# A transformer block with routed experts: GpSimd waits for each pair of indirect DMAs before it issues the next

## The chip, the cores and the metric

One core of a Trainium2 chip runs the whole kernel. The metric is the time of one execution on the device in microseconds (us). The kernel before was timed in three runs: 1318.27, 1317.21 and 1313.71 us, median 1317.21. TensorE is called PE in the rows, VectorE DVE, ScalarE ACT, GpSimd POOL and SyncE SP; the queue of a sequencer that issues DMAs has a q behind its name (SPq).

## The reference

`x` is 16 sequences of 512 tokens with 128 features, all float32. It is normalised, and attention with 16 heads of 8 and a mixture of 8 experts, of which each token takes its best 2, both read the normalised rows:

```python
gate_weights = softmax(x @ gate_w + gate_b)
topk_vals, topk_idx = top_k(gate_weights, 2)
h = gelu(x @ w1 + b1)                      # per expert, 128 -> 256
h = gelu(h @ w2 + b2)                      # 256 -> 256
expert_out = h @ w3 + b3                   # 256 -> 128
ffn = sum(topk_vals[..., None] * take(expert_out, topk_idx))
...
xn = layernorm(x)
out = x + attention(xn) + ffn
```

## The kernel before, in words

**Stages.** A setup normalises all 16 x 512 rows into `xn` (128 partitions x 64 tiles x 128), computes the gate, and lets POOL (`route()`, L447) work out for every token and each of its two picks a slot in a list that is sorted by expert: `slots`. Then follow 16 batches, one per sequence, each with the attention of its sequence. Batches 0 to 3 scatter the rows of `xn` into `xs_d` ("slot_rows" in HBM) by `slots`; batches 4 to 9 also run the experts, 12 tiles of 256 slots each, from `xs_d` into `ys_d` ("slot_outs"); batches 10 to 15 gather the expert rows of all 16 sequences back and combine them with the attention's result.

**Scatter and gather.** One indirect DMA moves one row of 128 features for each of 128 partitions (64 KB), by a column of `slots`. `scatter(g)` issues 8 of them, for the 4 token tiles of sequence g and 2 picks each; each of batches 0 to 3 calls it four times, 32 DMAs. `gather(g)` issues 8 DMAs into the buffer `gathered[g % 2]`; which sequences are gathered in which batch is in `COMBINED` (L228): three in batches 10, 11 and 15, two in 12 to 14, and the last after the loop. `gather(g)` waits with `s_comb` until the combine of sequence g - 2 has freed its buffer.

**Queues.** There is no scheduler: each engine runs the instructions in the order written, and waits on semaphores. POOL's order in a batch (`body`, L520) is: scatter or gather; the add of the bias `bo_s` to `xres` (L538); `split(b + 3)` (L412), which cuts q and k of the sequence three batches ahead into three bf16 parts each, once ACT has written them (`s_qf`, `s_kf`); from batch 1 to 3 the scatter also waits for `s_res`, the end of the last batch on DVE. SP writes the parts to HBM ("stack_rows") and reads them back in another shape into `qstack` and `kstack`.

**Attention in a batch.** 16 units (`u`): TensorE computes the scores of 4 heads x 128 keys (L839), ACT their exponentials into `probs` (L626), and TensorE multiplies with the values (L665, `pv_unit`). Beside it TensorE computes plain scores of the next batch (L653), whose row maxima DVE takes (L903, 64 in a batch) and splits (L909). Behind the units stand short serial steps, ending with `wo`: DVE adds attention and `xres` into `xn[b]` in place (L944) and counts up `s_res`.

**Who waits for the scatter and the gather.** `wo` on DVE waits for `s_xb` (the add, L538) and in batches 0 to 3 for `s_scat` of all DMAs up to its batch, because it overwrites the rows that they read. The first `pv_unit` of the next batch waits for `s_res`. Batch 4's loads of `xs_d` wait for all 128 scatters. `combine(g)` on DVE (L1045, 8 instructions) waits for all 8 DMAs of the gather; in batches 10 to 14 the first is placed from unit 5 of the batch, the second from unit 10, a third behind `v_proj`, all between the maxima.

The functions of POOL that the change touches:

Of the kernel before, what the change touches and what calls it, by code (L numbers as in the profile page):

```python
# [24 lines left out]
CH = SEQ // P  # L25
# [20 lines left out]
def build_block_kernel(nc, x, wq, wk, wv, wo, bq, bk, bv, bo, gate_w, gate_b, wall, ident, tri, iota, prio, out):  # L46

    with ExitStack() as ctx:
# [3 lines left out]
        def sem(name):  # L52
            return ctx.enter_context(nc.semaphore(name))
# [116 lines left out]
        s_scat = sem("s_scat")  # L170
# [5 lines left out]
        s_gath = [sem(f"s_gath{i}") for i in range(2)]  # L176
# [234 lines left out]
        def _(pool):  # L411
# [73 lines left out]
            def scatter(g):  # L485

                for t in range(CH * g, CH * (g + 1)):
                    for k in range(2):
                        pool.indirect_dma_start(  # L489
                            out=xs_d, out_offset=bass.IndirectOffsetOnAxis(ap=slots[:, k, t:t + 1], axis=0),  # L490
                            in_=xn[:, t, :], in_offset=None).then_inc(s_scat, 16)

            def gather(g):

                if g >= 2:
                    pool.wait_ge(s_comb, g - 1)
                for k in range(2):
                    for c in range(CH):
                        t = CH * g + c
                        pool.indirect_dma_start(  # L500
                            out=gathered[g % 2][:, CH * k + c, :], out_offset=None, in_=ys_d,
                            in_offset=bass.IndirectOffsetOnAxis(ap=slots[:, k, t:t + 1], axis=0)) \
                            .then_inc(s_gath[g % 2], 16)
# [16 lines left out]
            def body(b, i, par, moe):  # L520
                if isinstance(b, int) and b < MOE0:
                    if b == 0:
                        route()
                        pool.wait_ge(s_slots, 1)
                        pool.wait_ge(s_zero, 16 * ETILES * SLOT // CLEAR)
                        pool.wait_ge(s_xn, LN_GROUPS)
                    else:
                        pool.wait_ge(s_res, AHEAD + b)
                    for g in range(4 * b, 4 * b + 4):
                        scatter(g)  # L530
                for g in combined(b):
                    if g == 0:

                        for i in range(XBUFS):
                            pool.wait_ge(s_yst[i], 16 * AHEAD + 16 * ETILES // XBUFS)
                    gather(g)
                pool.wait_ge(s_xres, 16 * (b + 1))
                pool.tensor_tensor(xres[:, :, :], xres[:, :, :], bo_s[:, None, :].to_broadcast([P, CH, D]),  # L538
                                   ALU.add).then_inc(s_xb, 1)
                if has_qk(b):  # L540
                    split(b + 3)


            pool.wait_ge(s_const, CONSTANTS)
            batches(pool, body, loop_first=False)
            gather(NB - 1)


# [590 lines left out]
```

## Time and profile before

| | |
|---|---|
| median of 3 runs | 1317.21 us (1313.71 to 1318.27) |
| span of the profiled execution | 1566.8 us |
| time of the profiled execution around its span | not given; the span stands for it |
| busy share | PE 82%, DVE 56%, ACT 47%, POOL 27% |
| mean granted TensorE clock | 0.848 of full speed |
| indirect DMAs | 128 scatter (122.9 us of POOL), 128 gather (121.3 us) |
| chain that ended last | PE 70%, DVE 13%, issue 7%, another core or an unknown queue 7% |

The profile is that of one execution, which took 250 us more than the runs. Times in rows are counted from the span's start. A row of the timeline has the start, the time taken, engine, line, operation, output <- input, and in brackets how long the engine sat idle before it and what ended that; "issue" is waiting that the profile shows no cause for, "remote" a release from outside what it shows. The DMA instruction on POOL is the writing of descriptors, not the transfer.

### The profile page before, as it was taken

The page shows a single profiled execution, that of the slowest core. Times are in us where ns is not written, and L with a number is a line of the kernel's source. Part 1 is how long each engine was busy: PE and PEld are TensorE (multiplying, and loading weights), DVE is VectorE, ACT ScalarE, POOL GpSimd, SP SyncE. Part 2 cuts the span into 40 slices and gives each one's busy share as a digit, 9 for nine tenths or more (in the row PEclk, how much of TensorE's full clock was granted, in tenths as well). Part 3 has the DMA queues.
Part 4 walks back from the last instruction along what each step waited for, and adds up shares of the span by engine and source line. Part 5 has one row for each costly group of instructions (what it writes and reads, how often), then busy time and mean ns, then how long its engine had stood idle before and what let it go on. Part 6 is the DMA issues. An engine that isn't in the chain of part 4 may idle for free.

```text
span 1566.8 us, 21294 instructions
## 1 busy us (share of the span) xinstructions
PE 1292.2 (82%) x6562; PEld 576.2 (37%) x6562; DVE 884.1 (56%) x1746; ACT 730.0 (47%) x971; POOL 423.0 (27%) x444
## 2 busy tenths in 40 slices
PE   3567492938779999999999999999785987888977
PEld 1211130302213483662855826738322222313221
DVE  6995371726547728338266274482474766757821
ACT  2203251515436647546466465564452444534644
POOL 6328436071542100100101001001325241432340
PEclk9755695968869999989999989999787786959986
DMA  7842132241414456454663554547424241422020
GB/s 263 250 167 61 46 111 78 56 141 38 143 46 131 133 182 204 130 170 116 180 204 84 169 178 130 186 117 203 133 51 146 65 136 41 143 55 74 21 70 14
DMA packets 137212, 190.59 MB, mean 122 GB/s; under 512 B 13536, under 2 KB 107488, under 8 KB 137056
## 3 DMA queue, kind: packets, MB, share of 16 engines
q1 hardware_dynamic: 128912, 172.46, 36.6%
q0 software_dynamic: 8192, 16.79, 3.6%
q8 instruction: 55, 0.90, 0.2%
q14 instruction: 53, 0.43, 0.1%
HBM read 111.87 MB, written 73.92 MB: 119 GB/s over the span
## 4 chain that ended last, share of the span: by engine, by line
PE 70%; DVE 13%; issue 7%; another core or an unknown queue 7%; ACT 1%; DMA 1%; SPq 0%; POOL 0%; DVEq 0%; ACTq 0%
PE psV L665 16%; PE psS L839 14%; PE psM L653 11%; PE psS L743 8%; DVE mx L903 6%; PE psX L653 5%; PE psS L753 4%; PE psS L733 4%; DVE xn L896 1%; PE psS L706 1%; DVE w_e L1045 1%; PE psS L725 1%; PE psM L694 1%; ACT probs L626 1%
## 5 line engine op out<-in xcount | busy, mean ns | idle before, releaser
L626 ACT ACTIVATE probs<-psS 128x1024 f32<-128x1024 f32 x512 | 500.6, 1022 | 464.4 <-PE psS L839 294.8
L903 DVE TENSOR_REDUCE mx<-psM 128x1 f32<-128x512 f32 x688 | 452.4, 684 | 210.6 <-PE psM L653 88.9
L653 PE MATMUL psM<-kstack,qstack 72*128 72x512 bf16 x688 | 282.0, 432 | 122.2 <-DVE mx L903 100.1
L839 PE MATMUL psS<-qstack,kstack 75*128 75x512 bf16 x1024 | 346.2, 428 | 15.6 <-issue 5.3
L665 PE MATMUL psV<-probs,v_s 128*32 128x512 f32 x2048 | 319.2, 700 | 0.7 <-ACT ot L631 0.4
L903 DVE TENSOR_REDUCE mx<-psX 128x1 f32<-128x512 f32 x336 | 229.6, 683 | 103.2 <-issue 33.3
L653 PEld LDWEIGHTS psM<-kstack,qstack 72*128 72x128 bf16 x688 | 64.2, 102 | 374.4 <-DVE mx L903 262.4
L653 PE MATMUL psX<-kstack,qstack 72*128 72x512 bf16 x336 | 144.6, 430 | 59.7 <-DVE mx L903 43.2
L580 ACT ACTIVATE h<-psS,w_e 128x256 f32<-128x256 f32 x288 | 120.7, 470 | 154.0 <-PE psS L743 152.3
L500 POOL DMA_INDIRECT w_e<-slot_outs,slots x128 | 121.3, 947 | 204.2 <-DVE w_e L1045 125.2
L839 PEld LDWEIGHTS psS<-qstack,kstack 75*128 75x128 bf16 x1024 | 105.4, 106 | 163.5 <-issue 47.4
L421 POOL TENSOR_SCALAR parts<-qk_f 128x512 bf16<-128x512 f32 x28 | 17.4, 621 | 500.0 <-issue 246.6
L743 PE MATMUL psS<-h,w_e 128*128 128x256 f32 x576 | 136.2, 379 | 0.0
L489 POOL DMA_INDIRECT slot_rows<-xn,slots x128 | 122.9, 960 | 42.1 <-issue 40.6
L949 DVE COPY xT<-psS 128x256 f32<-128x256 f32 x72 | 30.6, 425 | 166.3 <-PE psS L725 166.3
L743 PEld LDWEIGHTS psS<-h,w_e 128*128 128x128 f32 x576 | 104.2, 190 | 14.2 <-ACT h L580 3.0
L538 POOL TENSOR_TENSOR xres<-xres,bo_s 128x512 f32<-128x512 f32 x16 | 20.4, 1273 | 288.4 <-DMA xres<-in_x 288.3
L653 PEld LDWEIGHTS psX<-kstack,qstack 72*128 72x128 bf16 x336 | 34.2, 102 | 173.8 <-DVE mx L903 110.6
L665 PEld LDWEIGHTS psV<-probs,v_s 128*32 128x32 f32 x2048 | 42.8, 115 | 115.5 <-issue 89.6
L753 PE MATMUL psS<-w_e,h 128*128 128x128 f32 x576 | 80.2, 282 | 0.2
L733 PE MATMUL psS<-xT,w_e 128*128 128x256 f32 x288 | 74.3, 380 | 0.0
L753 PEld LDWEIGHTS psS<-w_e,h 128*128 128x128 f32 x576 | 69.8, 191 | 4.3 <-ACT h L580 1.4
(148 smaller groups left out, 842.1 us busy)
## 6 DMA issues: line engine op xcount, KB each, us to landing
w_e<-in_wall SPq DMA_DIRECT2D x72, 578.0 KB, 4.0
stack_rows<-parts SPq DMA_DIRECT2D x84, 384.0 KB
qstack<-stack_rows SPq DMA_DIRECT2D x64, 288.0 KB
kstack<-stack_rows SPq DMA_DIRECT2D x64, 288.0 KB
slot_rows<-h SPq DMA_DIRECT2D x18, 512.0 KB, 9.3
xs<-slot_rows SPq DMA_DIRECT2D x72, 128.0 KB, 3.7
slot_outs<-ys SPq DMA_DIRECT2D x72, 128.0 KB, 3.8
stack_rows<-probs SPq DMA_DIRECT2D x12, 384.0 KB
```

Of the source, the lines that this page charges most:

```text
L489: pool.indirect_dma_start(out=xs_d, out_offset=bass.IndirectOffsetOnAxis(ap=slots[:, k, t:t + 1], axis=0), in_=xn[:, t, :], in_offset=None ...
L500: pool.indirect_dma_start(out=gathered[g % 2][:, CH * k + c, :], out_offset=None, in_=ys_d, in_offset=bass.IndirectOffsetOnAxis(ap=slots[: ...
L580: act.activation(dst[:, c, :], psS[:, bank, c * SLOT:(c + 1) * SLOT], ACT.Gelu, bias=w_e[t % WBUFS][:, at + c:at + c + 1]).then_inc(done, 1)
L626: act.activation(probs[:, u % CH, 2 * half:2 * half + 2, :], psS[:, 2 * half:2 * half + 2, :], ACT.Exp, scale=SCALE).then_inc(s_exp, 1)
L653: pe.matmul(max_banks[i % 3], qstack[par][0:STACK, h, c * P:(c + 1) * P], kstack[par][0:STACK, h, :], start=True, stop=True).then_inc(s_mx ...
L665: mm = pe.matmul(psV[32 * j:32 * (j + 1), :], v_s[par][:, kc, 9 * h:9 * h + 32], probs[:, u % CH, j, :], start=(kc == 0), stop=(kc == CH - 1),
L733: mm = pe.matmul(psS[:, 0, c * SLOT:(c + 1) * SLOT], w[:, c * P:(c + 1) * P], xT[t % 2][:, :], start=True, stop=True)
L743: mm = pe.matmul(psS[:, 1, c * SLOT:(c + 1) * SLOT], w[:, at:at + P], h1[:, k, :], start=(k == 0), stop=(k == 1))
L753: mm = pe.matmul(psS[:, 3, c * P:(c + 1) * P], h2[:, k, c * P:(c + 1) * P], w[:, at:at + D], start=(k == 0), stop=(k == 1))
L839: mm = pe.matmul(psS[:, j, :], kstack[par][0:SROWS, h, kc * P:(kc + 1) * P], qstack[par][0:SROWS, h, :], start=True, stop=True)
L903: dve.reduce_max(mx[:, c, h:h + 1], max_banks[(CH * h + c) % 3], AX.X).then_inc(s_mx, 1)
L949: dve.tensor_copy(xT[t % 2][:, :], psS[:, 2, 0:SLOT]).then_inc(s_xT, 1)
```

## The change

In `scatter`, from the second token tile of the kernel on, POOL first waits until all DMAs issued so far have landed (`s_scat` counts 16 for each), and then issues the tile's pair. In `gather` the loops change places, so that the two picks of a token tile become a pair, and from the second pair of a group on POOL waits until the group's earlier pairs have landed. Between two groups of a gather there is no such wait.

```diff
             def scatter(g):
 
                 for t in range(CH * g, CH * (g + 1)):
+                    if t:
+                        pool.wait_ge(s_scat, 2 * 16 * t)
                     for k in range(2):
                         pool.indirect_dma_start(
                             out=xs_d, out_offset=bass.IndirectOffsetOnAxis(ap=slots[:, k, t:t + 1], axis=0),
...
                 if g >= 2:
                     pool.wait_ge(s_comb, g - 1)
-                for k in range(2):
-                    for c in range(CH):
-                        t = CH * g + c
+                for c in range(CH):
+                    t = CH * g + c
+                    if c:
+                        pool.wait_ge(s_gath[g % 2], 16 * 2 * CH * (g // 2) + 2 * 16 * c)
+                    for k in range(2):
                         pool.indirect_dma_start(
                             out=gathered[g % 2][:, CH * k + c, :], out_offset=None, in_=ys_d,
```

POOL's queue in batch 0, from the last step of `route()` over the 32 scatter DMAs to the split of q, before:

```order
L480 TENSOR_SCALAR slots<-ys 128x64 [waits s_pool]
L489 DMA slot_rows<-xn,slots 18432x128 [waits s_xn,s_zero,s_slots]
L489 DMA slot_rows<-xn,slots 18432x128 x31
L538 TENSOR_TENSOR xres<-xres,bo_s 128x512 [waits s_xres]
L421 TENSOR_SCALAR parts<-qk_f 128x512 [waits s_rows,s_qf]
L423 TENSOR_TENSOR qk_r<-qk_f,parts 128x512 [waits s_part]
```

The last pair of that scatter and what is queued behind it, after the change (lines below the edit stand 2 or 4 lower):

```order
L491 DMA slot_rows<-xn,slots 18432x128 [waits s_scat]
L491 DMA slot_rows<-xn,slots 18432x128
L542 TENSOR_TENSOR xres<-xres,bo_s 128x512 [waits s_xres]
L421 TENSOR_SCALAR parts<-qk_f 128x512 [waits s_rows,s_qf]
L423 TENSOR_TENSOR qk_r<-qk_f,parts 128x512 [waits s_part]
```

The DMAs, the add and the split keep their order; every second DMA of the 32 has got a wait for the ones before it.

## Rows read from the trace of the kernel before

**Rows 1.** The page's first line.

```profile
span 1566.8 us, 21294 instructions
```

**Rows 2.** Timeline of DVE, L944: the end of batches 0, 3, 9, 12, 15.

```profile
219.58 0.69 DVE L944 TENSOR_TENSOR xn<-psV,xres 128x512 f32 x1 [1.80 <-PE psV L714]
...
490.68 0.69 DVE L944 TENSOR_TENSOR xn<-psV,xres 128x512 f32 x1 [1.80 <-PE psV L714]
...
1104.44 0.69 DVE L944 TENSOR_TENSOR xn<-psV,xres 128x512 f32 x1 [2.30 <-PE psV L714]
...
1352.73 0.69 DVE L944 TENSOR_TENSOR xn<-psV,xres 128x512 f32<-128x512 f32 x1 [1.59 <-PE psV L714]
...
1561.15 0.69 DVE L944 TENSOR_TENSOR xn<-psV,xres 128x512 f32<-128x512 f32 x1 [0.37 <-PE psV L714]
```

**Rows 3.** Timeline of DVE: the split of the maxima in batches 3 and 4.

```profile
481.02 0.20 DVE L909 TENSOR_SCALAR mparts<-mx 128x64 bf16<-128x64 f32 x1
...
535.39 0.20 DVE L909 TENSOR_SCALAR mparts<-mx 128x64 bf16<-128x64 f32 x1
```

**Rows 4.** Timeline of PE, L665: two neighbouring units of batch 5.

```profile
593.55 1.07 PE L665 MATMUL psV<-probs,v_s 128*32 128x512 f32 x8
...
596.39 1.07 PE L665 MATMUL psV<-probs,v_s 128*32 128x512 f32 x8
```

**Rows 5.** Timeline of DVE during the scatter of batch 1.

```profile
250.19 0.69 DVE L903 TENSOR_REDUCE mx<-psM 128x1 f32<-128x512 f32 x1 [11.92 <-remote]
```

**Rows 6.** The chain that ended last, batch 0 (start, time, what).

```profile
130.30 1.87 PE psV L665 x8
...
135.69 1.87 PE psV L665 x8
```

**Rows 7.** The instructions of L1045, one of two forms (ns min/median/max, first and last start).

```profile
L1045 DVE SCALAR_TENSOR_TENSOR w_e<-w_e,gate,xn x64: 339/344/2092, 1138.9 to 1562.8; 128x128 f32<-128x128 f32 x64
```

**Rows 8.** Timeline of POOL, from the scatter of batch 0 to that of batch 1.

```profile
137.81 1.17 POOL L489 DMA_INDIRECT slot_rows<-xn,slots  x1 [0.65 <-POOL slots L480]
...
178.15 1.27 POOL L538 TENSOR_TENSOR xres<-xres,bo_s 128x512 f32<-128x512 f32 x1
217.15 0.62 POOL L421 TENSOR_SCALAR parts<-qk_f 128x512 bf16<-128x512 f32 x1 [37.72 <-issue]
...
225.46 1.01 POOL L489 DMA_INDIRECT slot_rows<-xn,slots  x1 [0.28 <-POOL parts L428]
```

**Rows 9.** Timeline of POOL, one DMA of batch 0's scatter.

```profile
164.56 0.96 POOL L489 DMA_INDIRECT slot_rows<-xn,slots  x1 [0.30 <-issue]
```

**Rows 10.** Windows behind that DMA (stretch, us, busy by engine, clock, DMA share, GB/s).

```profile
165.85:166.09 0.24, 0.00 (x0) 0.00 (x0) 0.00 (x0) 0.00 (x0) 0.24 (x1) 0.50 0.00 0
166.09:166.25 0.16, 0.00 (x0) 0.00 (x0) 0.00 (x0) 0.00 (x0) 0.16 (x1) 0.50 1.09 384
166.25:166.43 0.18, 0.00 (x0) 0.00 (x0) 0.00 (x0) 0.00 (x0) 0.18 (x1) 0.50 0.10 23
166.43:166.75 0.32, 0.00 (x0) 0.00 (x0) 0.00 (x0) 0.00 (x0) 0.32 (x1) 0.50 0.00 0
```

**Rows 11.** Timeline of DVE and POOL: a combine that frees a gather's buffer.

```profile
1149.92 0.60 DVE L1045 SCALAR_TENSOR_TENSOR w_e<-w_e,gate 128x128 f32<-128x128 f32 x2
...
1150.79 0.94 POOL L500 DMA_INDIRECT w_e<-slot_outs,slots  x1 [21.92 <-DVE w_e L1045]
```

**Rows 12.** Windows over the scatter of batch 1 (PE, PEld, DVE, ACT, POOL busy).

```profile
225.50:240.50 15.00, 10.08 (x48) 2.58 (x45) 6.80 (x11) 5.04 (x6) 11.50 (x12) 0.82 0.91 287
240.50:265.60 25.10, 4.47 (x13) 0.74 (x13) 2.07 (x3) 1.63 (x3) 19.14 (x20) 0.50 0.17 58
```

**Rows 13.** The page's DMA issues (KB each, us from issue to landing).

```profile
xs<-slot_rows SPq DMA_DIRECT2D x72, 128.0 KB, 3.7
```

**Rows 14.** Timeline of POOL, the first gather DMA of batch 13.

```profile
1358.74 1.00 POOL L500 DMA_INDIRECT w_e<-slot_outs,slots  x1 [0.27 <-POOL parts L428]
```

**Rows 15.** The instructions of L500 (ns min/median/max, first and last start).

```profile
L500 POOL DMA_INDIRECT w_e<-slot_outs,slots x128: 940/944/1074, 1109.1 to 1524.9; - x128
```

## The prediction

> **What bounds the kernel now.** I read the span first [rows 1]: 1566.8 us in the profiled execution, against a median of 1317.21 us in the runs. 250 us stand between them, so before any row is used it has to be known which stretches are stretched. The ends of the batches tell that [rows 2]: `wo` of DVE (L944) ends batch 0 at 219.58, batch 3 at 490.68, batch 9 at 1104.44, batch 12 at 1352.73 and batch 15 at 1561.15. Batches 1 to 3 thus take (490.68 - 219.58) / 3 = 90.4 us each, although they hold attention alone.
>
> What an attention batch needs is seen in batch 4, where no indirect DMA runs: its 64 maxima are done, and `mx` is split, at 535.39, that is 44.7 us after the end of batch 3; the steps behind the split took 490.68 - 481.02 = 9.7 us in batch 3 [rows 2, 3]. That makes 54.4 us. It is TensorE's pace: one unit's `probs` matmuls follow the last unit's by 2.84 us [rows 4], 16 units 45.4 us. The other 36 us of each scatter batch are stalls like that of DVE at 250.19: 11.92 us idle, released by something "remote" that the profile does not know [rows 5], while POOL scatters.
>
> Are those stalls in the timed runs too? Sum the stretches without them: 127.5 us to the start of batch 0 (its first `probs` matmul at 130.30 less a unit [rows 6]), ten attention batches at 54.4, 1104.44 - 490.68 = 613.8 for batches 4 to 9, and 5.6 after 1561.15. That is 1290.9 us, and at most 128 x 0.344 = 44 us more for the combines on DVE (64 of each of two forms [rows 7]), 1335 us. The median, 1317.21, lies inside. **So the timed runs have next to none of these stalls, and there a scatter batch lasts about 54.4 us, not 90.** I make the sum with the profile's durations of single instructions, against the median, and not against the profile's gaps.
>
> **POOL's loop in the scatter batches.** The scatter of batch 0 starts at 137.81; the bias add (L538) behind its 32 DMAs starts at 178.15 and takes 1.27 [rows 8]. Start to end of the add: 41.6 us. Then POOL sits idle for 37.72 us, until ACT has written the next q [rows 8]. This gap invites the reading that 30 us may be added for nothing. It is a gap of the profiled execution only. The split takes 225.46 - 217.15 = 8.3 us up to the next scatter [rows 8]. POOL's loop per batch is 41.6 + 8.3 = 49.9 us, just 4.5 us under the 54.4.
>
> Who waits for POOL: DVE's `wo` waits for the batch's scatter (it overwrites `xn`) and for the add queued behind it; TensorE's `probs` matmul of the next batch waits for that `wo`; the split is queued behind the add, and the next scatter behind the split. So if POOL's loop is longer than TensorE's batch, the batch takes POOL's time.
>
> **What the change adds.** Fifteen waits inside each batch's 32 DMAs (the first wait of batches 1 to 3 is long fulfilled). Nothing is removed; in the gathers the order of the eight DMAs changes, but the combine waits for all eight, so the order is free. The price of one wait is the landing after the instruction's end, plus POOL's wake-up, less the 0.30 that stands between two DMAs anyway. The landing can be read where nothing else moves: the DMA instruction at 164.56 ends at 165.52; the DMA engines are at zero from 165.85 to 166.09, busy in the two stretches from 166.09 to 166.43, at zero again afterwards [rows 9, 10]. So it lands 0.9 us after the end. The wake-up is 0.27: DVE's combine ends at 1149.92 + 0.60 = 1150.52 and POOL, which waited for it, starts at 1150.79 [rows 11]. One wait: 0.91 + 0.27 - 0.30 = 0.88 us; fifteen: 13.2 us.
>
> While q, k parts are written (225.5 to 240.5) the DMA engines are 0.91 busy, against 0.17 in the 25 us after that [rows 12], and a landing there takes longer. Below: not at all, 0 us. Above: as long as the median load of `slot_rows`, 3.7 us [rows 13] in place of 0.9, for the three pairs that fit into 15 us, 8.4 us. I take 3, nearer the lower end, because POOL's DMAs of before kept their pace through that stretch (12 in 15.0 us, then 20 in 25.1 [rows 12]), so the engines do not hold them up for long, and a pair has two in flight, not a backlog. Loop after: 49.9 + 13.2 + 3 = 66.1 us, 11.7 over the 54.4; three batches, 35.1 us.
>
> Batch 0 starts with unit gaps of 5.39, 2.55 more than later, of which I count two [rows 4, 6]; its `wo` would end at 127.5 + 54.4 + 5.1 = 187.0. POOL allowed it at 137.81 + 41.6 + 0.8 = 180.2 before, and at 193.4 after: 6.4 us.
>
> A rule of the Trainium skill speaks against the change. Its page "DMA: Bandwidth & Descriptors", section "Anatomy of one DMA — SWDGE (gpsimd) path", says that the fixed cost of such a DMA, some 2.0 us, is mostly the wait for the write's receipt, which a queue of DMAs overlaps and a wait after each pair exposes. The row here has 0.9 us after the instruction's end; an estimate from the page's fit, 2.0 us plus 64 KB at its rate, 2.15 us counted from that end, would make fifteen waits 31.8 us in place of 13.2, the loop 81.7, and the whole about 1435 us.
>
> **Gathers.** The gather of batch 13 starts at 1358.74, 6.0 us after the `wo` of batch 12 [rows 2, 14]. Eight DMAs at 0.94 + 0.30 [rows 9, 15] and 0.9 to land: it is there 16.8 us into the batch, and its combine comes due after six units, 6 x 2.84 = 17.0. Three waits add 2.6 us, so DVE, which does the maxima too, is held 2.4; with three slow landings (8.4) 10.8. I take 5 for all gathers: the second and third group of a batch are due later. At the end, the last gather, issued at 1524.9, has over 30 us until the last combine at 1562.8 [rows 7, 15], so it costs nothing; if that cover went, its three waits would cost 2.6.
>
> **Sum**: 35.1 + 6.4 + 5 = 46.5 us; 1317.2 + 46.5 = **1364 us**, slower by 3.5%. Own range 1330 (half of 3 x 8.7, with no slow landing, nothing at batch 0 and at the gathers) to 1394 (8.4 slow landing per batch, 10.8 at the gathers: 51.3 + 14.8 + 10.8 = 77).
>
> **Rivals.**
> - *Hidden.* The runs do have longer scatter batches, over 66 us, as the profile's 90 would suggest, and POOL's 37.72 us gap takes up the waits. For it: that row itself. Against: the sum above, which leaves no room for 4 x 12 us. Time: 1317. Chance 0.13.
> - *Faster.* The stalls [rows 5] come from the dense issue of indirect DMAs, part of them is in the timed runs, and two in flight end them. The place is batches 0 to 3, and 10 to 13 with their gathers. It decides if stalls exceed what POOL goes over: if setup in the runs is 30 us shorter than the profile's 127.5, up to 30 us of stalls fit into the median; without half of them 1302. Against: the waits also lengthen POOL's part. Chance 0.12.
> - *Slow landings throughout.* Each lands as late as a median load of `slot_rows`: 3.7 us from its issue [rows 13], 2.7 after the end of descriptor writing, 40 us for fifteen waits. The loop is 90 us, 35.6 over; with batch 0 (33) and the gathers (11), 1317 + 107 + 44 = 1468. Against: the 0.9 us of [rows 10]. Chance 0.05. (The estimate from the page "DMA: Bandwidth & Descriptors" of the Trainium skill lies between this and the forecast.)
> - My forecast has the remaining 0.70.
>
> **How the numbers follow.** About 0.3% (4 us) is what a measurement here can tell from no change. Slower: 0.70 + 0.05 = 0.75; same 0.13; faster 0.12. The range from 1314 to 1394 holds about nine tenths of the forecast's 0.70, all of *hidden*, and a little of the third: some 0.78. It leaves out most of *faster* and all of *slow landings*.
>
> **What would show it.** In the profile after, the scatter's DMAs have an idle time of about 1.2 us before every second DMA; the add comes some 55 to 60 us after the scatter's start, not 40.3; the idle time before the first split shrinks from 37.72 to about 20. As the profiled batches are 85 to 94 us long, the profiled span need not grow although the runs do; if the stalls follow the density of DMAs, it may even shrink. Wrong I am if the runs stay within 4 us of 1317 (then the batch is longer than POOL's loop in the runs), or if they are faster (then the stalls are real), or if a wait costs far more than 0.88.

## The result, and the profile after

The changed kernel takes 1447.72 us (median of 4 runs, 1430.92 to 1451.81), the kernel before, run beside it on the same chip, 1317.74 us. The ratio of the runs, with its 95% interval, is 1.0934 [1.0841, 1.1027]: slower by 9.3%. The two medians lie 130 us apart (9.9%, inside the interval). The forecast was slower by 3.5%, 1364 us, with a range up to 1394. Direction and path came as forecast (POOL's loop outgrows the batch); the size is almost three times the one forecast.

The page of the changed kernel: its first line, and the groups of the indirect DMAs (scatter L491, gather L504; every line behind the scatter has moved by 2 or 4).

```profile
span 1449.7 us, 21293 instructions
...
L504 POOL DMA_INDIRECT w_e<-slot_outs,slots x128 | 121.6, 950 | 209.6 <-DMA w_e<-slot_outs,slots 121.0
L491 POOL DMA_INDIRECT slot_rows<-xn,slots x128 | 123.2, 963 | 154.7 <-DMA slot_rows<-xn,slots 131.0
```

The instructions last what they lasted before; what is new is the idle time before them, 131.0 and 121.0 us ended by a landing. The span is shorter than that of [rows 1], 1566.8: that profile was a poor witness, as the sixth experiment shows. Against that experiment's span of the same kernel before, 1321.6, this one is 128.1 us longer, as the runs are.

The waits of the changed kernel (who waits for what: us in total, times, longest):

```profile
POOL slot_rows L491 <- DMA slot_rows<-xn,slots: 131.0, 60, 4.7
...
POOL w_e L504 <- DMA w_e<-slot_outs,slots: 121.0, 48, 5.7
...
DVE xn L948 <- POOL xres L542: 87.9, 4, 25.6
...
DVE w_e L1049 <- DMA w_e<-slot_outs,slots: 23.2, 4, 9.3
```

The third row is the chain of the prediction: four times, once in each of batches 0 to 3, DVE's `wo` waits for POOL's bias add behind the scatter. The fourth row is DVE held by the gathers, once in each of batches 10 to 13. The same in DVE's timeline, the ends of batches 0 to 3, 9, 10, 13 and 15, which answer to [rows 2]:

```profile
206.61 0.69 DVE L948 TENSOR_TENSOR xn<-psV,xres 128x512 f32 x1 [14.57 <-POOL xres L542]
286.97 0.69 DVE L948 TENSOR_TENSOR xn<-psV,xres 128x512 f32 x1 [25.56 <-POOL xres L542]
366.25 0.69 DVE L948 TENSOR_TENSOR xn<-psV,xres 128x512 f32 x1 [22.68 <-POOL xres L542]
446.48 0.69 DVE L948 TENSOR_TENSOR xn<-psV,xres 128x512 f32 x1 [25.04 <-POOL xres L542]
...
1062.95 0.69 DVE L948 TENSOR_TENSOR xn<-psV,xres 128x512 f32 x1 [2.30 <-PE psV L718]
...
1142.72 0.68 DVE L948 TENSOR_TENSOR xn<-psV,xres 128x512 f32<-128x512 f32 x1
...
1348.91 0.69 DVE L948 TENSOR_TENSOR xn<-psV,xres 128x512 f32<-128x512 f32 x1 [1.75 <-PE psV L718]
...
1444.10 0.69 DVE L948 TENSOR_TENSOR xn<-psV,xres 128x512 f32<-128x512 f32 x1 [0.37 <-PE psV L718]
```

Batches 1 to 3 take 80.4, 79.3 and 80.2 us. In [rows 2] TensorE's matmuls released `wo` there (`<-PE psV`); now POOL does, and the idle time of 14.57 to 25.56 us is the whole engine's, since DVE's maxima for the next batch stand behind this `wo`.

One wait, in POOL's timeline: a quiet one (184.86), the end of the scatter of batch 0 and the way to the next.

```profile
166.00 0.96 POOL L491 DMA_INDIRECT slot_rows<-xn,slots  x1 [4.16 <-DMA slot_rows<-xn,slots]
...
182.38 0.96 POOL L491 DMA_INDIRECT slot_rows<-xn,slots  x1 [0.30 <-issue]
184.86 0.96 POOL L491 DMA_INDIRECT slot_rows<-xn,slots  x1 [1.52 <-DMA slot_rows<-xn,slots]
...
195.25 0.96 POOL L491 DMA_INDIRECT slot_rows<-xn,slots  x1 [4.40 <-DMA slot_rows<-xn,slots]
...
205.02 1.27 POOL L542 TENSOR_TENSOR xres<-xres,bo_s 128x512 f32<-128x512 f32 x1
206.25 0.63 POOL L421 TENSOR_SCALAR parts<-qk_f 128x512 bf16<-128x512 f32 x1
...
214.58 1.01 POOL L491 DMA_INDIRECT slot_rows<-xn,slots  x1 [0.28 <-POOL parts L428]
```

The four windows behind the DMA at 182.38 (columns as in [rows 10]: us, busy time of PE, PEld, DVE, ACT, POOL, clock, DMA share, GB/s):

```profile
183.34:183.90 0.56, 0.56 (x6) 0.16 (x8) 0.56 (x2) 0.56 (x1) 0.00 (x0) 1.00 0.00 0
183.90:184.07 0.17, 0.17 (x4) 0.00 (x0) 0.17 (x1) 0.17 (x1) 0.00 (x0) 1.00 1.07 386
184.07:184.25 0.18, 0.18 (x8) 0.00 (x0) 0.18 (x1) 0.18 (x1) 0.00 (x0) 1.00 0.05 0
184.25:184.86 0.61, 0.48 (x8) 0.00 (x0) 0.53 (x3) 0.61 (x2) 0.00 (x0) 1.00 0.00 0
```

The instruction ends at 183.34, its bytes move from 183.90 and have moved by 184.25: 0.91 us, just as in [rows 10]. But POOL starts only at 184.86, 0.61 later. The prediction took the last bytes for the landing, and 0.27 for the wake-up from [rows 11]. What POOL waits for is the semaphore, and the profile shows when that counts. First the scatter's DMAs of the changed kernel, from the start of the instruction to the landing (us); then one wait of the first experiment, whose scatter is the same, in the view of the chain that ended last (start, time, what):

```profile
DMA to landing us min/median/max: 2.2/2.2/5.4
```

```profile
151.19 2.21 DMA slot_rows<-xn,slots
153.40 0.27 issue
153.67 0.96 POOL slot_rows L491
```

The DMA's instruction takes 0.95 of the 2.21 us, so the landing comes **1.26 us after its end, not 0.91**: 0.35 after its bytes have moved. From the landing to POOL's start it takes 0.27, as the prediction had it; by the trace's records of the semaphore that holds for all sixty waits of the changed kernel, quick or slow. The quick wait is thus 1.26 + 0.27 = 1.53 us of idle time, and this is the least price: over all sixty waits it is 131.0 / 60 = 2.18 us.

SP's queue shows what meets a long one:

```profile
160.45 0.29 SPq L299 DMA_DIRECT2D qstack<-stack_rows  x1
160.79 0.42 SPq L299 DMA_DIRECT2D kstack<-stack_rows  x1
```

These two loads (288 KB each) are issued while the pair ahead of 166.00 is under way, and that wait lasts 4.16. Over all sixty waits of the two timelines: in 37 SP issued no DMA between the start of the pair and 0.6 us before the end of the wait, and they last 1.67 us on average, 31 of them under 1.6; in the 23 with such a DMA the mean is 3.01, with 7 of them under 1.6.

### The profile page after: what moved, and what is told of

Its sections match the earlier page's. It is cut to its first block and busy times, and to the rows that moved or that the text cites. A ratio compares the mean times of both kernels' runs of the same rounds, so it can differ in the third digit from the quotient of the medians.

```text
span 1449.7 us, 21293 instructions
## 1 busy us (share of the span) xinstructions
PE 1236.5 (85%) x6561; PEld 571.6 (39%) x6562; DVE 879.4 (61%) x1746; ACT 728.0 (50%) x971; POOL 423.7 (29%) x444
## 5 line engine op out<-in xcount | busy, mean ns | idle before, releaser
L657 PE MATMUL psM<-kstack,qstack 72*128 72x512 bf16 x688 | 274.8, 422 | 124.0 <-DVE mx L907 123.1
L843 PE MATMUL psS<-qstack,kstack 75*128 75x512 bf16 x1024 | 329.5, 409 | 11.9 <-issue 5.7
L669 PE MATMUL psV<-probs,v_s 128*32 128x512 f32 x2048 | 296.6, 653 | 0.6 <-ACT probs L630 0.6
L504 POOL DMA_INDIRECT w_e<-slot_outs,slots x128 | 121.6, 950 | 209.6 <-DMA w_e<-slot_outs,slots 121.0
L491 POOL DMA_INDIRECT slot_rows<-xn,slots x128 | 123.2, 963 | 154.7 <-DMA slot_rows<-xn,slots 131.0
L657 PE MATMUL psX<-kstack,qstack 72*128 72x512 bf16 x336 | 140.5, 418 | 6.7 <-DVE mx L907 6.5
L421 POOL TENSOR_SCALAR parts<-qk_f 128x512 bf16<-128x512 f32 x28 | 17.5, 625 | 305.9 <-ACT qk_f L571 239.9
L948 DVE TENSOR_TENSOR xn<-psV,xres 128x512 f32 (+1 forms) x16 | 11.0, 690 | 107.1 <-POOL xres L542 87.9
```

The costliest lines, as they stand in the source:

```text
L491: pool.indirect_dma_start(out=xs_d, out_offset=bass.IndirectOffsetOnAxis(ap=slots[:, k, t:t + 1], axis=0), in_=xn[:, t, :], in_offset=None ...
L504: pool.indirect_dma_start(out=gathered[g % 2][:, CH * k + c, :], out_offset=None, in_=ys_d, in_offset=bass.IndirectOffsetOnAxis(ap=slots[: ...
L657: pe.matmul(max_banks[i % 3], qstack[par][0:STACK, h, c * P:(c + 1) * P], kstack[par][0:STACK, h, :], start=True, stop=True).then_inc(s_mx ...
L669: mm = pe.matmul(psV[32 * j:32 * (j + 1), :], v_s[par][:, kc, 9 * h:9 * h + 32], probs[:, u % CH, j, :], start=(kc == 0), stop=(kc == CH - 1),
L843: mm = pe.matmul(psS[:, j, :], kstack[par][0:SROWS, h, kc * P:(kc + 1) * P], qstack[par][0:SROWS, h, :], start=True, stop=True)
```

## The experiments

Theory: POOL's own loop (49.9 us before [rows 8]) grows by the measured price of a wait, 1.88 us on average (2.18 idle less the 0.30 that was there [rows 9]), and where it exceeds the floor of a batch, the batch takes its length. Rivals: the gathers make up most of it; throttling as such or the new order costs; the waits are dear for another reason than the landing.

### 1 and 2: scatter alone, gather alone

The kernel before, with the waits of one half of the change:

```diff
 # 1
                 for t in range(CH * g, CH * (g + 1)):
+                    if t:
+                        pool.wait_ge(s_scat, 2 * 16 * t)
 # 2
-                for k in range(2):
-                    for c in range(CH):
-                        t = CH * g + c
+                for c in range(CH):
+                    t = CH * g + c
+                    if c:
+                        pool.wait_ge(s_gath[g % 2], 16 * 2 * CH * (g // 2) + 2 * 16 * c)
+                    for k in range(2):
```

> The waits of the scatter alone; the gathers as before. Theory (POOL's loop sets batches 0 to 3): the loop is the changed kernel's 80 us against the 54.4 of an undisturbed batch, so 3 x 25.6 = 77 us, and batch 0 about 20 more: about 1317 + 96 = 1413 us, the ends of batches 0 to 3 at 207, 287, 366 and 446 as in the changed kernel. Rival (the added time comes from something that both parts share, such as TensorE's clock or DMA traffic, and is not the sum of two separate waits): well under 1390.

> The waits of the gathers (and their new order) alone; the scatter as before. Theory: DVE waits for the gather's landing in four batches, 23 to 34 us in the changed kernel, so 1341 to 1352 us. Rival (gathers hidden, all of the loss is in the scatter): within 4 us of 1318.

Measured: scatter alone 1415.81 us, ratio 1.0710 [1.0628, 1.0791]; gather alone 1346.70, ratio 1.0181 [1.0086, 1.0275]; the kernel before on that chip 1321.35. The waits of the scatter kernel:

```profile
POOL slot_rows L491 <- DMA slot_rows<-xn,slots: 132.3, 60, 4.8
...
DVE xn L946 <- POOL xres L540: 89.0, 4, 25.8
```

and of the gather kernel:

```profile
POOL w_e L502 <- DMA w_e<-slot_outs,slots: 120.6, 48, 6.0
...
DVE w_e L1047 <- DMA w_e<-slot_outs,slots: 21.9, 4, 8.9
```

Each half has the waits that it has in the whole change. In the first, batches 1 to 3 take 80.2, 78.8 and 80.5 us, in the second 55.6, 59.4 and 53.8. The halves add up to 94.5 + 25.3 = 119.8 us, 7.1% and 1.8% of the 9.3%. So some 94 us are the scatter's and some 25 the gathers' (by its interval 11 to 36); that the gathers make up most of it is out.

### 3: each wait for the pair before the last

Two pairs may be in flight. Even and odd pairs count on semaphores of their own, and whoever waited for the whole scatter or gather now waits for both.

```diff
-        s_scat = sem("s_scat")
+        s_scat = [sem(f"s_scat{i}") for i in range(2)]
...
                 for t in range(CH * g, CH * (g + 1)):
+                    if t > 1:
+                        pool.wait_ge(s_scat[t % 2], 2 * 16 * (t // 2))
...
-                            in_=xn[:, t, :], in_offset=None).then_inc(s_scat, 16)
+                            in_=xn[:, t, :], in_offset=None).then_inc(s_scat[t % 2], 16)
...
+                    if c > 1:
+                        pool.wait_ge(s_gath[g % 2][c % 2], 16 * CH * (g // 2) + 2 * 16 * (c // 2))
```

> The same number of waits in scatter and gather, each for the pair before the last one, with a semaphore for even and one for odd pairs, so that two pairs are in flight. Theory (a wait costs because POOL idles through landing and wake-up): an earlier pair has landed 0.9 us after its end, while the pair between takes 2.5, so the waits cost nothing outside the stretches of heavy DMA: 1314 to 1330 us. Rival (a wait instruction between two DMAs has a price of its own, about 0.6 us each, whether fulfilled or not): 15 x 0.6 = 9 us on a loop with 4.5 us to spare, 4.5 x 3 + 9 and a few us at the gathers, about 1345 us. Its profile also tells whether the stalls of the profiled kernel before return with four DMAs in flight.

Measured: 1324.03 us (10 runs), ratio 1.0065 [1.0019, 1.0110]. Its waits:

```profile
POOL slot_rows L492 <- DMA slot_rows<-xn,slots: 21.4, 19, 3.7
...
POOL w_e L505 <- DMA w_e<-slot_outs,slots: 14.1, 10, 2.8
```

With 62 waits in the scatters and 32 in the gathers (63 and 48 in the change), POOL stood idle 21.4 + 14.1 = 35.5 us in place of 131.0 + 121.0 = 252.0, and batches 1 to 3 take 55.6, 63.8 and 54.9. What costs is neither the wait instruction nor POOL's wake-up by itself, but that nothing is queued while a landing is waited for. The interval leaves out 1, but the medians lie only 2.7 us (0.2%) apart; what is left of a cost here is not placed.

### 4 and 5: half as many waits, twice as many

Scatter alone, with a wait after every fourth DMA (7 in a batch), and after every DMA (31):

```diff
 # 4
+                    if t and t % 2 == 0:
+                        pool.wait_ge(s_scat, 2 * 16 * t)
                     for k in range(2):
 # 5
                     for k in range(2):
+                        if t or k:
+                            pool.wait_ge(s_scat, 16 * (2 * t + k))
```

> The scatter waits after every fourth DMA instead of every second, 7 waits in a batch; gathers as before. Theory (linear in the waits, 1.88 us each as measured in the changed kernel, once the loop is over 54.4): 49.9 + 7 x 1.88 = 63 us, 3 x 8.7 + about 7 = 33 us more than before, about 1350 us. Rival (what counts is how many DMAs are in flight): as before, 1318, or as with pairs, 1413.

> The scatter waits after every single DMA, 31 waits in a batch; gathers as before. Theory (linear, 1.88 us each, all of it on POOL's loop): loop 49.9 + 31 x 1.88 = 108 us, batch 0 ends at 180.2 + 58.3 = 238.5, batch 3 at 563 instead of 352: 1318 + 211 = 1529 us. Rival (the slow landings are those of a pair behind each other, a single one costs the least idle time seen, 1.53 - 0.30 = 1.23 us): loop 88 us, batch 3 ends at 482, about 1448 us.

Measured: fours 1364.22 us, ratio 1.0302 [1.0209, 1.0395], batches 1 to 3 65.1, 68.2, 71.0; singles 1493.76, ratio 1.1353 [1.1288, 1.1419], batches 100.8, 99.9, 101.0. The waits of the fours:

```profile
POOL slot_rows L491 <- DMA slot_rows<-xn,slots: 73.8, 28, 4.8
...
DVE xn L946 <- POOL xres L540: 46.9, 4, 15.8
```

and of the singles:

```profile
POOL slot_rows L491 <- DMA slot_rows<-xn,slots: 235.1, 123, 5.2
...
DVE xn L946 <- POOL xres L540: 175.4, 4, 47.2
```

The fours came out between the 1350 of the theory and the 1413 of the rival, the singles between 1448 and 1529. A wait is dearer after four DMAs (73.8 / 28 = 2.64 us idle) and cheaper after one (235.1 / 123 = 1.91): a fixed price of 1.88 was too plain. With each kernel's own mean idle time, less 0.30, the loop comes out: 49.9 + 7 x 2.34 = 66.3 (measured mean of batches 1 to 3: 68.1), 49.9 + 15 x 1.88 = 78.1 (80.0), 49.9 + 31 x 1.61 = 99.8 (100.6). So above the floor the batch is POOL's loop, to within 2 us.

### 6: the kernel before, profiled once more

No edit: the same kernel, one more execution.

> The kernel before itself, profiled once more. Theory (the stalls of its first profile, 36 us in each scatter batch, belong to that one execution and not to the kernel): a span of 1302 to 1327 us, scatter batches of 54 to 60 us, no idle time of DVE with an unknown releaser of 7 us or more in them. Rival (dense indirect DMAs stall the other engines whenever the kernel is profiled): a span near 1567 us again, and batches near 90.

Measured: 1323.49 us, span 1321.6. DVE's timeline, the ends of batches 0 to 3, 9 and 15:

```profile
183.35 0.69 DVE L944 TENSOR_TENSOR xn<-psV,xres 128x512 f32 x1 [2.58 <-DMA slot_rows<-xn,slots]
...
238.95 0.69 DVE L944 TENSOR_TENSOR xn<-psV,xres 128x512 f32 x1 [1.80 <-PE psV L714]
...
299.90 0.69 DVE L944 TENSOR_TENSOR xn<-psV,xres 128x512 f32 x1 [1.80 <-PE psV L714]
...
353.68 0.69 DVE L944 TENSOR_TENSOR xn<-psV,xres 128x512 f32 x1 [1.80 <-PE psV L714]
...
961.72 0.69 DVE L944 TENSOR_TENSOR xn<-psV,xres 128x512 f32 x1 [2.30 <-PE psV L714]
...
1315.96 0.69 DVE L944 TENSOR_TENSOR xn<-psV,xres 128x512 f32<-128x512 f32 x1 [0.37 <-PE psV L714]
```

and POOL's, from the add of batch 0 to the scatter of batch 1:

```profile
178.36 1.28 POOL L538 TENSOR_TENSOR xres<-xres,bo_s 128x512 f32<-128x512 f32 x1
180.14 0.62 POOL L421 TENSOR_SCALAR parts<-qk_f 128x512 bf16<-128x512 f32 x1 [0.51 <-issue]
...
188.46 1.00 POOL L489 DMA_INDIRECT slot_rows<-xn,slots  x1 [0.28 <-POOL parts L428]
```

Batches 1 to 3 take 55.6, 60.9 and 53.8 us, not 90.4, and no idle time is ended by "remote". The gap of 37.72 us of [rows 8] is 0.51 us here. The stalls of [rows 5] belonged to that one execution; what caused them stays open. Why the second of the three is longer, the windows over the ends of batches 0 to 2 tell (columns as above):

```profile
183.35:238.95 55.60, 51.81 (x302) 18.65 (x300) 45.94 (x79) 35.32 (x40) 38.35 (x41) 1.00 0.48 143
238.95:299.90 60.95, 57.47 (x305) 19.76 (x304) 44.60 (x79) 36.09 (x40) 39.04 (x42) 0.92 0.44 132
```

TensorE is busy 5.7 us longer with the same work, at a mean granted clock of 0.92 and not 1.00; what lowered it there no run shows. In the changed kernel the granted clock of batches 1 to 3 is lower still, 0.84, but TensorE is busy there for only 55 to 56 of 80 us: POOL sets their length.

With this profile the 128.1 us between the two spans can be placed: 206.61 - 183.35 = 23.3 up to the end of batch 0; 239.9 - 170.3 = 69.5 in batches 1 to 3; 616.5 - 608.0 = 8.4 in batches 4 to 9; 381.2 - 354.2 = 26.9 in batches 10 to 15. The third of these lies within the spread of the other kernels, whose code is the same in those batches (605.8 to 618.9 in the profiles of the experiments), and 7.0 of it are TensorE's busy time, at a granted clock of 0.97 against 0.99. The fourth is loose too: in the kernels whose gathers don't wait, batches 10 to 15 take 339.8 to 358.9 us.

### 7: the gathers' new order without waits

```diff
-                for k in range(2):
-                    for c in range(CH):
-                        t = CH * g + c
+                for c in range(CH):
+                    t = CH * g + c
+                    for k in range(2):
```

> The new order of the gather's eight DMAs alone, without any wait. Theory (only the waits cost): 1318, within 0.5%. Rival (the order itself costs, for instance because two gathers of one token tile follow each other): 1341 to 1352 us as with the gather's waits.

Measured: 1317.36 us (10 runs) against 1320.84, ratio 0.9973 [0.9931, 1.0016]. The order is free, as the prediction had it.

### 8 and 9: only the early waits of a batch, only the late ones

Where in the batch are the waits dear? Scatter alone, waits ahead of pairs 2 to 8 of each batch (7), or of pairs 9 to 16 (8):

```diff
 # 8
+                    if t % 16 in range(1, 8):
+                        pool.wait_ge(s_scat, 2 * 16 * t)
 # 9
+                    if t % 16 in range(8, 16):
+                        pool.wait_ge(s_scat, 2 * 16 * t)
```

> Scatter waits only at the second to eighth pair of each batch, 7 waits, while the q and k parts are written and the stacks are first read; the other pairs and the gathers as before. Theory (the waits that meet SP's DMAs are the dear ones: in the changed kernel those seven idle about 2.9 us each, so 2.6 more than without): loop 49.9 + 18.2 = 68 us in batches 1 to 3, about 1363 us. Rival (all waits cost the same 1.88): loop 63 us, about 1349 us.

> Scatter waits only at the ninth to sixteenth pair of each batch, 8 waits, one more than in the last kernel; the rest as before. Theory (there most waits idle only 1.53 us, 1.85 in the mean, 1.55 more than without): loop 49.9 + 12.4 = 62 us, about 1346 us, less than the seven early ones. Rival (equal price): 8 x 1.88, loop 65 us, about 1354 us, more than the seven early ones.

Measured: early 1370.79 us, ratio 1.0312 [1.0231, 1.0393]; late 1363.44, ratio 1.0300 [1.0223, 1.0378]. The wait of the early ones:

```profile
POOL slot_rows L491 <- DMA slot_rows<-xn,slots: 71.2, 28, 4.2
```

and of the late ones:

```profile
POOL slot_rows L491 <- DMA slot_rows<-xn,slots: 67.7, 32, 4.9
```

An early wait idles 71.2 / 28 = 2.54 us, a late one 67.7 / 32 = 2.12. Both times lie above both figures of their expectations, and the early ones are dearer by far less than expected: batches 1 to 3 take 66.9, 66.2, 67.5 with the early ones and 67.0, 64.6, 65.6 with the late ones, and the times of the two are not told apart. The slow landings are not a matter of the batch's first stretch: late waits meet the stack loads that SP issues all through the batch. Counted as above, waits with an SP DMA issued meanwhile last 3.06 (early) and 2.78 (late), the others 2.03 and 1.60. Of the 14 early ones without such a DMA 7 last over 1.6 us all the same, so what SP issues during the pair is not all of it.

## Why the prediction was right in direction and wrong in size

**Right.** *The floor of 54.4 us, and that the stalls of the profiled execution are not in the runs*: the sixth experiment has 55.6, 60.9 and 53.8 and no stalls; the floor holds at a granted clock of 1.00. *POOL's loop of 49.9 us becomes the batch once it is over the floor*: experiments 1, 4 and 5 give it at three lengths. *The wake-up of 0.27*, *the free order of the gathers* and *the hidden end of the kernel* (batch 15 ends 1449.7 - 1444.1 = 5.6 us before the end, as before) held too.

**Wrong: the step "What the change adds", whose price of a wait has the landing too short, in a quiet moment and under traffic.**

- *The quick landing.* "So it lands 0.9 us after the end" was read from the moved bytes [rows 10]. The semaphore counts 1.26 us after the end, so a wait costs at least 1.26 + 0.27 - 0.30 = 1.23 us, not 0.88. Fifteen: 18.5 in place of 13.2 us. The term stood as a measured one, with no bound of its own; the page of the kernel before gives no time from issue to landing for these DMAs.
- *The slow landings.* "I take 3" per batch, for three pairs in the stretch where parts are written. The mean idle time of 2.18 against the least, 1.53, makes 15 x 0.65 = 9.8 us, more than the upper end of 8.4, and not from that stretch alone: the stack loads of SP run through the batch. The argument that POOL's DMAs of before kept their pace there said nothing of landings, since nobody waited for them.
- Together the loop is 80.0 us, not 66.1: 25.6 over the floor in place of 11.7. The three batches cost 69.5 us where 35.1 were forecast (less than 3 x 25.6, because they took 56.8 on average without the waits, not 54.4).

*Batch 0* was put at 6.4 us and cost 23.3. The forecast's own way, with the price as measured, gives the end: POOL's scatter and add of batch 0 take 206.29 - 139.62 = 66.7 us, not 41.6 + 13.2, which adds 11.9 to 193.4, and they started 1.8 later than in [rows 8]; that makes 207.1 against 206.61. The rest of the difference is the end without the waits, 183.35 and not 187.0.

*The gathers* were put at 5 and cost some 25 by the runs, 26.9 by the two spans. There too a wait idles 121.0 / 48 = 2.52 us, less 0.30 is 2.22 where 0.88 was taken: 6.7 for the three of a gather, not 2.6. And DVE was held not once, in batch 13, but in each of batches 10 to 13. Two of the four rows in DVE's timeline of the changed kernel:

```profile
1089.11 0.61 DVE L1049 SCALAR_TENSOR_TENSOR w_e<-w_e,gate,xn 128x128 f32<-128x128 f32 x2 [8.11 <-DMA w_e<-slot_outs,slots]
...
1305.04 0.74 DVE L1049 SCALAR_TENSOR_TENSOR w_e<-w_e,gate,xn 128x128 f32<-128x128 f32 x2 [9.28 <-DMA w_e<-slot_outs,slots]
```

These holds are 23.2 us in all, against 5.5 in the second profile of the kernel before, 17.7 more. Batches 10 to 13 in that profile, and in the one of the changed kernel:

```profile
961.72:1216.54 254.82, 236.08 (x1217) 78.19 (x1218) 205.22 (x398) 143.81 (x158) 118.05 (x124) 0.89 0.43 126
1062.95:1348.91 285.96, 247.35 (x1217) 81.18 (x1218) 207.24 (x398) 144.21 (x158) 116.23 (x122) 0.84 0.39 112
```

They take 31.1 us longer. TensorE is busy 11.3 us longer with the same 1217 matmuls, at a granted clock of 0.84 against 0.89; holds and clock together come near the 31.1. Whether the holds lowered the clock no run here shows. Batch 15 goes the other way, 41.3 against 45.5, at a clock of 1.00 against 0.89, and so the sum is 26.9.

So the three terms make 23.3 + 69.5 + some 25 = 118 of the 130 us, where 46.5 stood; the rest is no more than what the batches without indirect DMAs vary by. The own range ended at 77 because its upper end lengthened three landings out of fifteen and left the others at 0.91.

**The rivals.** *Hidden* falls: the gap of 37.72 us was that execution's. *Faster* falls with the stalls. *Slow landings throughout* (1468) is only 20 us off, but not as a mechanism: 31 of 37 undisturbed waits, and 38 of all 60, end after less than 1.6 us of idle time, so most landings come about 1.27 us after the instruction's end, not 2.7, and a minority is slow. The estimate by the Trainium skill, page "DMA: Bandwidth & Descriptors", section "Anatomy of one DMA — SWDGE (gpsimd) path", gave a landing 2.15 us after the instruction's end, with the wake-up 2.42 us of idle time per wait, and about 1435 us in all, the nearest figure of the prediction. That was near by luck. The section's fit is for a whole DMA, setup included; counted from the issue its 2.15 us agree with the 2.2 from issue to landing in a quiet moment, but the prediction counted them from the end of the instruction, 0.96 later. The trace has 1.53 us of idle time in a quiet wait, not 2.42; the mean, 2.18, comes nearer, and it consists of quick and slow landings. That a queue of DMAs hides the landing and a wait exposes it is the prediction's own step, and the third experiment shows it: 35.5 us idle with a further pair queued, 252.0 without.

**The signs named beforehand.** "Idle about 1.2 us before every second DMA": 1.53 at least, 2.18 on average. "The add 55 to 60 us after the scatter's start": 65.4 in batch 0 and 70.8 in batch 1. "The gap before the first split shrinks to about 20": it is gone (206.25), and was never there. "The span may shrink": it did, for no reason that lies in the change.

No version beat the kernel before. If two pairs in flight suffice for what the throttle is wanted for, the third experiment's form has it at 0.65%, by the ratio of the runs, in place of 9.3%.

## What to carry to other kernels

Here a wait for a DMA's landing on the engine that issues the DMAs costs landing plus wake-up each time (1.26 + 0.27 us at least), and it lengthens that engine's loop, which is to be compared with the batch's floor; waiting one pair later bounds what is in flight at two pairs and gives back nearly all of the time. Moved bytes are not yet a landing: take the price of a wait from a wait of the same kind (an engine woken by a landing, with the traffic that runs beside it), and where no row has one, give that term bounds too. A profiled execution whose span is far above the runs can be read for durations, but its gaps are no slack.

## What was not expected of the hardware

- A scatter DMA's semaphore counts 0.35 us after its last bytes have moved, and POOL starts 0.27 us after that, just as after DVE's instruction [rows 11]: the wake-up is the same for both. The section of the Trainium skill named above puts a DMA's fixed cost mostly on the receipt of the write; here only 0.35 of the 2.2 us lie behind the last bytes, and 183.90 - 182.38 = 1.52 ahead of the first, 0.96 of them the instruction.
- A scatter DMA's landing under other traffic: the idle time of a wait goes from 1.53 up to 4.7 us; with an SP DMA issued meanwhile it is 3.01 on average, without 1.67. That the stack loads are the cause is supported by this count and was not tried by taking them away.
- One execution of the kernel before ran with a span of 1566.8 us, with stalls released by "remote", and another with 1321.6 and none.
